# A state-space convolution and a gated linear layer on one core: small loads moved behind two large ones, and warm-up products in three places

### What does this kernel compute?

```
K = 2.0 * einsum('hn,hnl->hl', Cs, exp(dtA * arange(1024))).real   # one kernel per feature
u = x * mask
y = (irfft(rfft(u, 2048) * rfft(K, 2048))[..., :1024] + u * D) * mask
out = y @ W.T + b                                                   # 1024 x 1024
scores = y @ gate_w.T + gate_b                                      # four ranks
r = the rank (8, 16, 32 or 64) with the highest score, for each row
result = x + out + (y @ A[:r].T) @ B[:, :r].T
```

### What does the change do?

The loads of gate_bias, b_raw and bias_raw, which SyncE issued ahead of the first store of convolution kernels, are issued behind the Toeplitz loads of tiles 0 and 1. The wait for bias_zeroed moves with them. No load changes in size. Of the warm-up products (ones times ones, 512 columns, whose result nothing reads) there were 4 and 6 in two places; now there are 4, 4 and 5, the first 4 in a new place ahead of the second swap_waves.

```diff
-WARM_UP = (4, 6)
+WARM_UP = (4, 4, 5)
...
             sp.dma_start(len_i[:], lengths.partition_broadcast(P)).then_inc(len_in, 16)
+            sp.wait_ge(pad_out, 16)
+            store_kernels(0)
+            load_toep(0, 0)
+            store_kernels(1)
+            load_toep(1, 1)
             sp.dma_start(gate_bias[:], gate_b.partition_broadcast(P)).then_inc(gate_in, 16)
             sp.dma_start(b_raw[:], lora_b).then_inc(b_in, 16)
             sp.wait_ge(bias_zeroed, 1)
             sp.dma_start(bias_raw[0:HALF], lora_b[0:HALF]).then_inc(bias_in, 16)
             for row in (HALF, LAST):
                 sp.dma_start(bias_raw[row:row + 1], bias.partition_broadcast(1)).then_inc(bias_in, 16)
-            sp.wait_ge(pad_out, 16)
-            store_kernels(0)
-            load_toep(0, 0)
-            store_kernels(1)
-            load_toep(1, 1)
             load_x(2, 0)
             load_x(3, 1)
...
             sum_waves(0, 0)
             sum_reach(0)
+            warm_up(WARM_UP[0])
             swap_waves(1, 1)
             sum_waves(1, 1)
-            warm_up(WARM_UP[0])
+            warm_up(WARM_UP[1])
             sum_reach(1)
             sum_squares(1, 1)
-            warm_up(WARM_UP[1])
+            warm_up(WARM_UP[2])
             convolve(0, 0)
             convolve(1, 1)
             first_linear()
```

### What does the profiler show before the change?

The page is one execution under the profiler, slowest core; times in us unless marked ns, Lnnn a source line. Parts: engine busy times, 40 slices in busy tenths (PEclk is TensorE's granted clock), DMA queues, the critical chain, the costliest instruction groups (busy, mean ns, idle before and its releaser), DMA issues.

```text
span 339.4 us, 8175 instructions
## 1 busy us (share of the span) xinstructions
PE 310.1 (91%) x2908; PEld 233.9 (69%) x2908; DVE 215.2 (63%) x763; ACT 158.8 (47%) x321; POOL 3.7 (1%) x20
## 2 busy tenths in 40 slices
PE   0147998979999999999999999999999999999996
PEld 0024975846868696868777786869686877868664
DVE  7985679886666758576666666674867465433232
ACT  3996498468254444628272644445372422201000
POOL 4000000000000000000000000000000000000000
PEclk9999999997999999999999999999999999999999
DMA  7937956156845757382918375574829192813011
GB/s 261 412 110 242 323 171 253 41 179 230 281 164 184 260 171 273 112 317 85 324 71 277 143 237 204 183 258 143 299 86 350 67 297 94 308 67 124 2 62 62
DMA packets 33201, 65.58 MB, mean 193 GB/s; under 512 B 7386, under 2 KB 9562, under 8 KB 33180
## 3 DMA queue, kind: packets, MB, share of 16 engines
q1 hardware_dynamic: 33180, 65.30, 55.7%
HBM read 55.81 MB, written 8.68 MB: 190 GB/s over the span
## 4 chain that ended last, share of the span: by engine, by line
PE 79%; DVE 13%; DMA 4%; issue 2%; ACT 2%; DVEq 0%; SPq 0%
PE lin L576 48%; PE conv L553 26%; PE lin L597 4%; DVE w_lo L683 2%; DMA toep<-kernels 2%; DMA kernels<-k_parts 1%; ACT w_hi L432 1%; DVE y_lo L1004 1%; PE k_sums L526 1%; DVE y L683 1%; DMA rate<-rates 1%; DVE res L683 1%; PE z_turned L586 1%; DVE ex_p L683 1%; DVE sm_n L683 0%
## 5 line engine op out<-in xcount | busy, mean ns | idle before, releaser
L576 PE MATMUL lin<-w_hi,y_hi 128*128 128x364 f16 x384 | 122.6, 319 | 0.1
L576 PE MATMUL lin<-w_hi,y_lo 128*128 128x364 f16 x384 | 122.4, 319 | 0.0
L576 PE MATMUL lin<-w_lo,y_hi 128*128 128x364 f16 x384 | 122.2, 318 | 0.0
L553 PE MATMUL conv<-x_hi,toep 128*128 128x256 f16 (+7 forms) x1024 | 103.9, 229 | 3.2 <-DMA toep<-kernels 2.2
L553 PE MATMUL conv<-x_lo,toep 128*128 128x256 f16 (+7 forms) x512 | 96.4, 228 | 0.0
L553 PEld LDWEIGHTS conv<-x_hi,toep 128*128 128x128 f16 x1024 | 80.3, 99 | 8.5 <-DVE x_lo L867 4.4
L576 PEld LDWEIGHTS lin<-w_hi,y_lo 128*128 128x128 f16 x384 | 37.4, 97 | 22.4 <-issue 0.3
L683 DVE SCALAR_TENSOR_TENSOR y<-conv,y_scale,mask 128x256 f32<-128x256 f32 x64 | 28.0, 479 | 38.9 <-PE conv L553 38.8
L438 ACT ACTIVATE y_hi<-y 128x1024 f16<-128x1024 f32 x16 | 16.9, 1056 | 76.3 <-DVE y L683 76.3
L576 PEld LDWEIGHTS lin<-w_hi,y_hi 128*128 128x128 f16 x384 | 37.5, 98 | 20.8 <-issue 0.5
L576 PEld LDWEIGHTS lin<-w_lo,y_hi 128*128 128x128 f16 x384 | 37.6, 98 | 20.4 <-issue 0.3
(11 more groups left out here) (158 smaller groups left out, 270.8 us busy)
## 6 DMA issues: line engine op xcount, KB each, us to landing
toep<-kernels SPq DMA_DIRECT2D x32, 1024.0 KB, 8.0
xc<-x_cols SPq DMA_DIRECT2D x16, 512.0 KB, 3.8
res<-x_rows SPq DMA_DIRECT2D x16, 512.0 KB, 9.5
out<-res SPq DMA_DIRECT2D x15, 512.0 KB, 2.8
w_raw<-weights SPq DMA_DIRECT2D x4, 1092.0 KB, 8.4
kernels<-k_parts SPq DMA_DIRECT2D x64, 4.0 KB, 1.4
swapped<-wave SPq DMA_DIRECT2D x24, 32.0 KB, 2.4
b_raw<-lora_b SPq DMA_DIRECT2D x1, 512.0 KB, 15.1
```

The lines of the kernel that those rows point to most:

```text
L553: mm = pe.matmul(conv[h // 2][:, h % 2, d:BLOCKS], toep[:, u, h, part, d * P:(d + 1) * P], x[:, u, h, 0:n], start=(d == 0 and part == 0 an ...
L576: mm = pe.matmul(lin[c][:, 0:CH], first[:, u, k], second[:, k, c * CH:(c + 1) * CH], start=(k == 0 and first is y_hi and second is w_hi), ...
```

### How long did it take before?

| | before |
|---|---|
| median of three runs | 340.23 us |
| the profiled execution's own time | 341.2 us |
| its span | 339.4 us |
| TensorE matmul (PE) busy | 310.1 us, 91% |
| VectorE (DVE) busy | 215.2 us, 63% |
| ScalarE (ACT) busy | 158.8 us, 47% |
| share of the chain that ended last | PE 79%, DVE 13%, DMA 4% |
| granted TensorE clock, mean | 0.995 |

### What happened to the run time?

Slower: a run takes 1.2% more time than it did.

The changed kernel took 343.88 us, the median of four runs (342.49 to 344.58), against 340.0 us for the kernel before (four runs, 338.04 to 340.41). The ratio is 1.012, with a 95% interval of 1.0066 to 1.0175: slower by 3.9 us, and the interval spans some 2.2 to 6.0 us. The profiled execution took 344.56 us, with a span of 342.8 us (before 339.4).

The account below looks back on a forecast made before the run. The prediction took a start-up chain through VectorE's weights' scale, then TensorE, busy 91% of the span, to set the end. With the scale 4.0 us late, 340.2 + 4.1 = 344.3 us, range 342.0 to 346.3.

Parts of the forecast that it names:

- the wait for gate_bias would end last: VectorE, ahead of w_square: gate_bias lands near 40.3 us, where w_square ran at 31.08 before; slower given 0.83.
- the shift passes through unshrunk: From the start-up chain to the end: w_scale 4.0 us late, everything behind it shifts by about 4 us.
- the first Toeplitz load is issued near 22.2 us: SyncE's queue: earlier stores land at about 22.2 us, so this load and tile 0's convolution start about 1.7 us earlier.
- the second Toeplitz load follows the first by 9.1 us: SyncE's queue: stores behind the first Toeplitz load land about 9.1 us after its issue; second load issued at about 31.3 us.
- gate_bias lands about 9 us after the second Toeplitz load is issued: SyncE's queue, worked in order: gate_bias, behind the second Toeplitz load issued at about 31.3 us, lands near 40.3 us.
- VectorE needs 2.6 us from w_square to the end of w_scale: VectorE's weights' scale: about 2.6 us of its own work, so w_scale ends near 42.9 instead of 38.87 us.
- TensorE's slow products behind its idle time: TensorE, around tile 0's last feature: idle, then some products slow; the 1.01 us wait at 58.45 us absorbs part.
- with gate_bias early the time would be 338.0 us: Rival: gate_bias passes the Toeplitz packets, lands before about 36 us; w_scale some 2.2 us earlier, 338.0 us; faster given 0.13.
- more warm-up products may shorten the first products of tile 0: TensorE, tile 0's convolution: the first 48 products' 5.92 us may shrink; 24 later ones took 1.52 us.

### Why was the prediction right, and where its steps missed?

The main cause: the change put a load of 2 KB, gate_bias, behind 2 x 1024 KB of Toeplitz data (tile 1's convolution kernels, read back from HBM) in one queue, and VectorE waits for it ahead of w_square, the first step of the weights' scale w_scale. The split of the weights and, later in VectorE's order, x_lo (the low part of x, for which TensorE waits ahead of tile 2) come behind that scale. gate_bias landed at 39.97 us; VectorE had stood idle for 9.36 us. With this load alone put back early the kernel took 335.57 us (ratio 0.9902 to the kernel before); with the load left late and only VectorE's wait moved to the first reader it took 336.08 us (0.9903); and with this load alone moved late in the kernel before, that one took 344.91 us (1.0171). The loads of B and the biases stayed late in the first two of these runs, and those were faster than the kernel before (338.88 us beside all three).

- **That the wait for gate_bias would end last, and that the kernel would be slower by about 4 us.** Right: 344.3 us was forecast and 343.88 us measured, 3.9 us above the 340.0 us of before. That the two agree within 0.5 us is partly luck: the forecast had a shift of 4.1 us, the profiles show 3.3 to 3.4, and the interval of the ratio spans 2.2 to 6.0 us.
- **That the shift passes through unshrunk.** Right. w_scale came 3.33 us late (42.20 against 38.87 us) and so did tile 2 (61.78 against 58.45); from tile 2 to the end it was 281.0 us before and after.
- **That the first Toeplitz load is issued near 22.2 us and tile 0 starts about 1.7 us earlier.** The size was half of what was measured. In the kernel before, the load was issued at 23.86 us; the forecast let the small stores that it waits for land by 22.2. It was issued at 20.48 us, as soon as SyncE had issued those stores, and tile 0 started 3.38 us earlier (26.73 against 30.11 us).
- **That the second Toeplitz load follows the first by 9.1 us.** Right: 9.05 us (20.48 to 29.53), against 9.06 before. It waits for tile 1's stores, which stand behind the first load in the queue. They were issued 1.00 us behind that load in the kernel before and 4.27 us behind it in the changed one, and landed after the same 9.1 us: their place in the queue set their landing. With the step above, the second load came at 29.53 us and not at 31.3.
- **That gate_bias lands about 9 us after the second Toeplitz load is issued, near 40.3 us.** It landed 10.44 us after it (29.53 to 39.97); with gate_bias alone moved late, and no load of B behind it, it was 9.60 us, and what makes the difference was not tried. The later landing behind it and the early Toeplitz load nearly cancel, and 39.97 us came out close to 40.3 by that luck. The mechanism holds: issued just ahead of the Toeplitz load it landed in 2.7 us, and just behind it in 9.43 us. The Trainium skill, "DMA: Bandwidth & Descriptors", section "Queues, rings and completion order", says that each DMA engine takes the descriptors of one ring in ring order; the 2.7 and 9.43 us agree with that.
- **That VectorE needs 2.6 us from w_square to the end of w_scale.** It was 2.23 us (39.97 to 42.20). With the 0.3 us by which gate_bias landed sooner than forecast, w_scale was 3.33 us late and not 4.0.
- **That TensorE's slow products behind its idle time would be taken up only in part by its wait of 1.01 us ahead of tile 2.** The forecast went from a scale 4.0 us late to a time 4.1 us longer. The wait took up all of it: TensorE's last product ahead of tile 2 ended at 61.07 us (61.78 - 0.71), 3.63 us later than before (58.45 - 1.01 = 57.44), and tile 2 began 3.33 us later, with the wait down to 0.71 us. Both waits end with x_lo, behind the late scale, so the wait is slack for TensorE's own lateness and takes nothing off the shift of VectorE's chain. VectorE did wait 0.53 us for the last slow products, but its next wait, for ScalarE's y_hi, was shorter by about as much (1.41 against 1.84 us).
- **That with gate_bias early the time would be 338.0 us.** Too small a gain. With the load put back early the kernel took 335.57 us against 338.88 us for the kernel before on the same chip, 3.3 us faster; w_scale ended 5.2 us earlier than before, not 2.2, because the convolution of tile 0 started earlier than forecast (27.34 us, against 30.11 before less the 1.7 forecast) and only its first products ran at half speed. The second Toeplitz load then held tile 1 and kept part of that back: tile 2 started 4.19 us earlier.
- **That more warm-up products may shorten the first products of tile 0.** They did not show in the time: with the load early, the kernel with thirteen took 335.57 us (0.9902, interval 0.9866 to 0.9939) and with the old ten 336.21 us (0.9918, 0.9882 to 0.9955).

### What carries over to other kernels?

Before a load is moved back in a queue, look for every engine that waits for its semaphore and where in that engine's order the wait stands, not only where the data are read: here the changed kernel first read gate_bias at 63 us, and VectorE waited for it from 31 us on. Then a late load can cost nothing once the wait stands at the reader, as the 336.08 us show that were measured with the wait moved. The same small load landed in 2.7 us ahead of 2 x 1024 KB and in 9.43 us behind them, so a small load that something waits for is better issued first.

### What did the runs show of the hardware?

- **TensorE's clock after idle time.** In the changed kernel TensorE did nothing from 32.4 to 40.2 us. The stretches of its profile show the granted clock fall meanwhile:

```profile
33.00:36.00 3.00, 0.00 (x0) 0.00 (x0) 0.00 (x0) 0.00 (x0) 0.00 (x0) 1.00 0.89 324
36.00:39.00 3.00, 0.00 (x0) 0.00 (x0) 0.00 (x0) 0.00 (x0) 0.00 (x0) 0.56 0.86 324
39.00:42.00 3.00, 1.82 (x11) 1.50 (x12) 1.93 (x9) 0.00 (x0) 0.00 (x0) 0.50 1.03 275
42.00:45.00 3.00, 3.00 (x49) 2.89 (x48) 2.17 (x13) 2.76 (x3) 0.00 (x0) 0.80 0.64 216
```

  The column after POOL's is the granted clock: 1.00 (2.4 GHz), then 0.50 (1.2 GHz), and higher again once products ran. The 24 products of the last feature of tile 0 took about 3.0 us at that level (40.23 to 43.20), where 24 took 1.52 us in the chain of waits before. The Trainium skill, "TensorE: Matmul & The Clock Gate", section "What's actually happening", names the same two levels, 1.2 GHz when idle and 2.4 GHz when busy; the trace agrees.

- **The granted clock does not always show a slow start.** In the profile of before it reads 1.00 from 30 to 36 us, here in the second half of that stretch:

```profile
33.00:36.00 3.00, 3.00 (x30) 2.64 (x27) 0.00 (x0) 0.00 (x0) 0.00 (x0) 1.00 0.64 128
```

  Yet the first 48 products took 5.92 us there, about twice the 3.2 us of the same 48 in the changed kernel (26.73 to 29.94). The durations of the products are the surer sign here. Why the records miss it stays open.

- **A slow start does not end at the same place in every execution.** The last five warm-up products, the same instructions begun at 25.21 and 25.25 us, took 1.68 us in the changed kernel and 2.29 us in the one with gate_bias loaded early, and tile 0 started at 26.73 and at 27.34 us. Up to there only the place of a load differs between the two, and every product before started at the same times within 0.05 us. So of the 3.38 us by which tile 0 starts earlier in the changed kernel's profile, about 0.6 us may be that execution's own. These are single profiles.

- **A tiny load ahead of others.** In the kernel before, taking the 2 KB of gate_bias from ahead of B and the biases let the first Toeplitz load be issued 1.4 us earlier (22.46 against 23.86 us). With B and the biases behind the Toeplitz loads it was issued at 20.48 us with gate_bias late and at 20.52 us with gate_bias early, so there the tiny load made no difference. These are single profiles, and the cause of the 1.4 us was not tried.
